# Real and imaginary parts in one matmul in the Fourier stage of a four-stage kernel

### What is the reference?

```python
xf = jnp.fft.rfft2(x.astype(jnp.float32), axes=(1, 2), norm='ortho')
xf = xf.reshape(B, H, Wf, nb, bs)               # H = W = 56, Wf = 29, nb = 8 blocks of bs = 8 channels
xk = xf[:, -km:, :km]                           # km = 29
xr, xi = (jnp.real(xk), jnp.imag(xk))
o1r = jax.nn.relu(einsum('bhwni,nio->bhwno', xr, w1[0]) - einsum(..., xi, w1[1]) + b1[0])
o1i = jax.nn.relu(einsum('bhwni,nio->bhwno', xi, w1[0]) + einsum(..., xr, w1[1]) + b1[1])
o2r = einsum('bhwno,nok->bhwnk', o1r, w2[0]) - einsum(..., o1i, w2[1]) + b2[0]
o2i = einsum('bhwno,nok->bhwnk', o1i, w2[0]) + einsum(..., o1r, w2[1]) + b2[1]
o2r, o2i = softshrink(o2r, 0.01), softshrink(o2i, 0.01)
full = full.at[:, -km:, :km].set(jax.lax.complex(o2r, o2i))   # zeros elsewhere
out = jnp.fft.irfft2(full, s=(H, W), axes=(1, 2), norm='ortho')
return out + x
```

### Which lines change?

In the first transforms the cosine and the sine table stand side by side, so that one matmul gives both products with the real and the imaginary part next to each other along the free axis. After the transform along h the four products (cosine and sine, of the real and of the imaginary part) aren't added there: partitions hold (channel, part) and the free axis holds (cosine, sine), and the first dense layer has a second weight matrix and accumulates two matmuls per output. The turn transposes both parts in one transpose. The transform back along h takes rows of 29 frequencies and columns of (frequency along w, part), with half of the channels in the upper and half in the lower partitions; the last transform adds the cosine and sine products in PSUM with two rounds of matmuls. A bank is now copied by one engine instead of two, the channel halves of the last addition are two instructions, and the clearing of V is gone.

```diff
-DFT_PARTS = [("w_real", KW), ("w_imag", KW), ("h_real", KH), ("h_imag", KH), ("back_h_real", H), ("back_h_imag", H), ("back_w", 64)]
+DFT_PARTS = [("w", 2 * KW), ("h", 2 * KH), ("back_h", 2 * H), ("back_w_cos", 64), ("back_w_sin", 64), ("signs", 2)]
...
-            for w in k["w"]:
-                dve.tensor_scalar(w[C:D, 0:C], w[C:D, 0:C], -1.0, None, ALU.mult)
+            for n in range(2):
+                w = k["w"][0][:, n, C * n:C * n + C]
+                dve.tensor_scalar(w, w, k["tab"][:, SIGNS + n:SIGNS + n + 1], None, ALU.mult)
+            w = k["w"][1]
+            dve.tensor_scalar(w[C:D, 0:C], w[C:D, 0:C], -1.0, None, ALU.mult)
...
-    KWS = [17, KW - 17]
-    LO, HI = 0, 64
+    KW1 = (KW // 2, KW - KW // 2)
+    KP = 32
...
-    STAGE = [("along_w", 4), ("along_h", 2), ("dense1", 2), ("dense2", 2), ("turn", 4), ("back_h", 8), ("back_w", LAST)]
+    W_C, H_KW, TURN_KW, BACK_C = 8, 8, 4, 8
+
+    STAGE = [("along_w", C // W_C), ("along_h", -(-KW // H_KW)), ("dense1", 2), ("dense2", 2), ("turn", -(-KW // TURN_KW)), ("back_h", C // BACK_C), ("back_w", LAST)]
...
-            OWNERS.append({"dense1": ("act",), "dense2": ("dve",), "back_w": ("dve",), "along_h": (("act", "dve")[j % 2],)}.get(name, ("act", "dve")))
+            OWNER.append({"dense1": "act", "dense2": "dve", "back_w": "dve"}.get(name, ("act", "dve")[j % 2]))
...
-        Z = sb("Z", [P, C, KW])
-        S = sb("S", [P, KW, KH])
-        S1 = sb("S1", [P, FREQ])
+
+        Z = sb("Z", [ROW, C, 2, KW])
+        S = sb("S", [P, KW, 2, KH])
+        S1 = sb("S1", [P, KW, KH])
...
-        turned = sb("turned", [P, KW, C])
-        V = sb("V", [P, C, H])
+        turned = sb("turned", [KH, KP, 2, C])
+
+        V = sb("V", [P, C // 2, 2, H])
...
-                for m in range(16):
+                for m in range(W_C):
                     for u in range(2):
                         rows = slice(ROW * u, ROW * u + W)
-                        for lo, part in ((LO, "w_real"), (HI, "w_imag")):
-                            mm = pe.matmul(at[lo + T * u:lo + T * u + T, m * KW:(m + 1) * KW], x[rows, :, 16 * j + m], tabs(part, rows), start=True, stop=True)
+                        mm = pe.matmul(at[T * u:T * u + T, m * 2 * KW:(m + 1) * 2 * KW], x[rows, :, W_C * j + m], tabs("w", rows), start=True, stop=True)
                 mm.then_inc(mm_done, 1)
 
 
             done("along_w")
+            waves = Z[:, :, :, :].rearrange("p c r n -> p (c r) n")
+            for j in range(dict(STAGE)["along_h"]):
+                at = bank("along_h", j)
+                for kw in range(H_KW * j, min(H_KW * j + H_KW, KW)):
+                    m = kw - H_KW * j
+                    mm = pe.matmul(at[:, m * 2 * KH:(m + 1) * 2 * KH], waves[:, :, kw], tabs("h", slice(0, ROW)), start=True, stop=True)
+                mm.then_inc(mm_done, 1)
+
+            done("along_h")
             for j in range(2):
-                at = bank("along_h", j)
-                for m in range(KWS[j]):
-                    for lo, part in ((LO, "h_real"), (HI, "h_imag")):
-                        mm = pe.matmul(at[lo:lo + C, m * KH:(m + 1) * KH], Z[:, :, KWS[0] * j + m], tabs(part), start=True, stop=True)
+                at = bank("dense1", j)[:, 0:KW1[j] * KH]
+                for n in range(2):
+                    mm = pe.matmul(at, wd[0][:, n, :], S[:, half(j), n, :], start=(n == 0), stop=(n == 1))
                 mm.then_inc(mm_done, 1)
...
-            pe.wait_ge(shrunk, 2)
-            for j in range(4):
+            for j in range(dict(STAGE)["turn"]):
                 at = bank("turn", j)
-                for kw in range(8 * j, min(8 * j + 8, KW)):
-                    for lo in (LO, HI):
-                        mm = pe.matmul(at[lo:lo + KH, (kw - 8 * j) * C:(kw - 8 * j + 1) * C], S2[lo:lo + C, kw, :], ident[lo:lo + C, lo:lo + C], start=True, stop=True)
+                pe.wait_ge(shrunk, 1 if TURN_KW * j + TURN_KW <= KW1[0] else 2)
+                for kw in range(TURN_KW * j, min(TURN_KW * j + TURN_KW, KW)):
+                    m = kw - TURN_KW * j
+                    mm = pe.transpose(at[0:KH, m * P:(m + 1) * P], S2[:, kw, :], ident[:, :])
                 mm.then_inc(mm_done, 1)
...
-            for j in range(8):
+            rows_of = turned[:, :, :, :].rearrange("p n r c -> p (n r) c")
+            for j in range(C // BACK_C):
                 at = bank("back_h", j)
-                for m in range(8):
-                    for lo, part in ((LO, "back_h_real"), (HI, "back_h_imag")):
-                        mm = pe.matmul(at[lo:lo + KW, m * H:(m + 1) * H], turned[:, :, 8 * j + m], tabs(part), start=True, stop=True)
+                for m in range(BACK_C // 2):
+                    for side in range(2):
+                        c = C // 2 * side + BACK_C // 2 * j + m
+                        mm = pe.matmul(at[ROW * side:ROW * side + ROW, m * 2 * H:(m + 1) * 2 * H], rows_of[:, :, c], tabs("back_h", slice(0, KH)), start=True, stop=True)
                 mm.then_inc(mm_done, 1)
...
-            for j in range(LAST):
-                at = bank("back_w", j)
-                for u in range(2):
-                    t = H // 2 * u + GT * j
-                    mm = pe.matmul(at[ROW * u:ROW * u + ROW, 0:C * GT], tabs("back_w"), V[:, :, t:t + GT], start=True, stop=True)
-                mm.then_inc(mm_done, 1)
+
+            for jt in range(2):
+                for n, name in enumerate(("back_w_cos", "back_w_sin")):
+                    for side in range(2):
+                        at = bank("back_w", 2 * jt + side)
+                        for u in range(2):
+                            rows, t = slice(ROW * side, ROW * side + ROW), H // 2 * u + 2 * GT * jt
+                            mm = pe.matmul(at[ROW * u:ROW * u + ROW, 0:C // 2 * 2 * GT], tabs(name, rows), V[rows, :, n, t:t + 2 * GT], start=(n == 0), stop=(n == 1))
+                mm.then_inc(mm_done, 2)
...
+            for j in range(LAST):
+                dve.wait_ge(mm_done, FIRST["back_w"] + 2 * (j // 2) + 2)
+                ts, first = slice(GT * j, GT * j + GT), GT * (j % 2)
+                for side in range(2):
+                    cs = slice(C // 2 * side, C // 2 * side + C // 2)
+                    at = ps[:, (FIRST["back_w"] + 2 * (j // 2) + side) % BANKS, 0:C // 2 * 2 * GT].rearrange("p (c t) -> p c t", t=2 * GT)
+                    ins = dve.tensor_tensor(Y[:, ts, cs].rearrange("p t c -> p c t"), at[:, :, first:first + GT], x[:, ts, cs].rearrange("p t c -> p c t"), ALU.add)
+                ins.then_inc(out_by["dve"], 1)
...
-            pool.memset(turned[:, :, :], 0.0).then_inc(cleared, 1)
-            pool.wait_ge(cleared, 1)
-            pool.memset(V[:, :, :], 0.0).then_inc(cleared, 1)
+            pool.memset(turned[:, KW:, :, :], 0.0).then_inc(cleared, 1)
```

More of the change, by code:

```diff
@@ L1757, in fourier_constants @@
     sem = lambda name: signals.enter_context(nc.semaphore(f"fft_{name}"))
-    k = {"tab": buffer("tab", [P, sum(n for _, n in DFT_PARTS)]), "w": [buffer("w1", [P, D]), buffer("w2", [P, D])], "b": [buffer("b1", [P, 1]), buffer("b2", [P, 1])]}
+    k = {"tab": buffer("tab", [P, sum(n for _, n in DFT_PARTS)]), "w": [buffer("w1", [P, 2, D]), buffer("w2", [P, D])], "b": [buffer("b1", [P, 1]), buffer("b2", [P, 1])]}
     loaded, cleared = sem("loaded"), sem("rows_cleared")
     LOADS = 5
+    SIGNS = sum(n for _, n in DFT_PARTS) - 2
     def later(tokens):
         def load(queue):
-            for dst, src in ((k["tab"], "dft"), (k["w"][0], "fourier_w1"), (k["w"][1], "fourier_w2"), (k["b"][0], "fourier_b1"), (k["b"][1], "fourier_b2")):
-                queue.dma_start(dst[:, :], a[src]).then_inc(loaded, 16)
+            for dst, src in ((k["tab"][:, :], "dft"), (k["w"][0][:, :, :], "fourier_w1"), (k["w"][1][:, :], "fourier_w2"), (k["b"][0][:, :], "fourier_b1"), (k["b"][1][:, :], "fourier_b2")):
+                queue.dma_start(dst, a[src]).then_inc(loaded, 16)
             queue.wait_ge(loaded, 16 * LOADS)
@@ L1789, in fourier_stage @@
     T, ROW = 32, 64
-    FREQ = KW * KH
-    HALF = [FREQ // 2, FREQ - FREQ // 2]
-    KWS = [17, KW - 17]
-    LO, HI = 0, 64
+    KW1 = (KW // 2, KW - KW // 2)
+    KP = 32
     BANKS = 8
@@ L1796, in fourier_stage @@
     LAST = H // 2 // GT
-    STAGE = [("along_w", 4), ("along_h", 2), ("dense1", 2), ("dense2", 2), ("turn", 4), ("back_h", 8), ("back_w", LAST)]
-    FIRST, OWNERS = {}, []
+    W_C, H_KW, TURN_KW, BACK_C = 8, 8, 4, 8
+    STAGE = [("along_w", C // W_C), ("along_h", -(-KW // H_KW)), ("dense1", 2), ("dense2", 2), ("turn", -(-KW // TURN_KW)), ("back_h", C // BACK_C), ("back_w", LAST)]
+    FIRST, OWNER = {}, []
     for name, n in STAGE:
-        FIRST[name] = len(OWNERS)
+        FIRST[name] = len(OWNER)
         for j in range(n):
-            OWNERS.append({"dense1": ("act",), "dense2": ("dve",), "back_w": ("dve",), "along_h": (("act", "dve")[j % 2],)}.get(name, ("act", "dve")))
```

(94 more changed lines are left out.)

### What did one profiled run look like?

How to read it: one execution, slowest core, us unless ns; L and a number is a source line. 1 busy time by engine, 2 the same in 40 slices (tenths; PEclk the granted TensorE clock), 3 DMA queues, 4 the chain that set the end, 5 groups by cost and what they waited for, 6 DMA issues and landing times. The chain is left out here.

```text
span 849.6 us, 15663 instructions; the slowest of 8 cores (835.6 to 849.6 us)
## 1 busy us (share of the span) xinstructions
PE 690.5 (81%) x6543; PEld 350.5 (41%) x6543; DVE 536.3 (63%) x875; ACT 336.5 (40%) x716; POOL 149.7 (18%) x69
## 2 busy tenths in 40 slices
PE   7999999999998887999774567688856868862587
PEld 3622332332334666766532443233334323322465
DVE  3535665566544777899928554865684685598324
ACT  3223444444444538566313334155424235602112
POOL 5000000000002002899800000130040040011200
PEclk8759999999999999999986877979999989986559
DMA  3200000000000000000000000000000000000001
GB/s 63 67 14 1 1 1 1 1 2 1 1 1 1 2 2 1 3 3 3 3 1 0 1 2 0 1 0 1 1 1 0 1 0 1 1 0 0 3 2 40
DMA packets 14936, 4.82 MB, mean 6 GB/s; under 512 B 13267, under 2 KB 14867, under 8 KB 14867
## 3 DMA queue, kind: packets, MB, share of 16 engines
q1 hardware_dynamic: 13981, 3.67, 2.0%
q10 hardware_dynamic: 886, 0.16, 0.1%
HBM read 3.02 MB, written 0.80 MB: 5 GB/s over the span
## 5 line engine op out<-in xcount | busy, mean ns | idle before, releaser
L358 DVE TENSOR_REDUCE nl_part<-nl_banks 112x1 f32<-112x448 f32 x196 | 112.7, 619 | 91.9 <-PE nl_banks L202 91.6
L329 ACT ACTIVATE nl_probs<-nl_banks 128x448 f32<-128x448 f32 (+1 forms) x175 | 86.2, 542 | 122.7 <-PE nl_banks L243 122.7
L202 PE MATMUL nl_banks<-nl_phi,nl_theta 32*112 32x448 f32 x392 | 103.7, 619 | 0.0
L234 PE MATMUL nl_banks<-nl_theta,nl_phi 32*128 32x448 f32 (+1 forms) x350 | 98.4, 615 | 0.0
L257 PE MATMUL nl_banks<-nl_probs,nl_g 128*33 128x448 f32 (+1 forms) x350 | 89.1, 570 | 0.0
L925 POOL TENSOR_TENSOR nodes<-tri_area,tri_v2s 128x1792 f32<-128x1792 f32 x20 | 79.7, 4022 | 16.3 <-ACT tri_area L763 9.5
L925 DVE TENSOR_TENSOR tri_area<-tri_area,tri_banks 128x1792 f32<-128x1792 f32 x36 | 71.1, 2014 | 3.4 <-ACT tri_banks L829 3.2
L1280 PE MATMUL gat_banks<-gat_gather,nodes 128*64 128x98 f32 (+1 forms) x448 | 47.5, 364 | 28.4 <-POOL nodes L1485 14.3
L1480 POOL TENSOR_TENSOR nodes<-tokens,gat_rows 128x896 f32<-128x896 f32 x8 | 16.7, 2083 | 257.1 <-DVE tokens L1562 257.1
L1292 PE MATMUL gat_banks<-gat_xg,gat_wqk 128*128 128x480 f32 (+2 forms) x80 | 44.4, 645 | 12.5 <-DVE gat_xg L1511 12.5
L1280 PEld LDWEIGHTS gat_banks<-gat_gather,nodes 128*64 128x64 f32 x448 | 29.3, 166 | 55.6 <-issue 27.7
(11 more groups left out here) (233 smaller groups left out, 1166.9 us busy)
## 6 DMA issues: line engine op xcount, KB each, us to landing
out_dram<-fft_Y SPq DMA_DIRECT2D x8, 98.0 KB
gat_wvp<-in_graph_wvp_dram SPq DMA_DIRECT2D x2, 192.0 KB
nl_x_in<-in_x_dram SPq DMA_DIRECT2D x1, 320.0 KB
nl_x_in<-in_x_dram SPq DMA_DIRECT2D x1, 304.0 KB
nl_x_in<-in_x_dram SPq DMA_DIRECT2D x2, 128.0 KB, 4.1
gat_wqk<-in_graph_wqk_dram SPq DMA_DIRECT2D x1, 256.0 KB
fft_tab<-in_dft_dram SPq DMA_DIRECT2D x1, 146.0 KB, 2.1
tri_wo<-in_L_conv_Wo_dram SPq DMA_DIRECT2D x8, 8.0 KB
```

The lines of the kernel that those rows point to most:

```text
L202: mm = pe.matmul(bank[0:TT, 0:NQ], projected[THETA][r:r + D, q:q + TT], projected[PHI][r:r + D, kc * NQ:(kc + 1) * NQ], start=True, stop=True)
L234: pe.matmul(at_of(c, m), projected[PHI][r:r + D, m * P:m * P + KT[m]], projected[THETA][r:r + D, cols], start=True, stop=False)
L329: act.activation(probs[0:KT[m], i % 4, :], ps[0:KT[m], S_BANKS[i % 3], 0:NQ], ACT.Exp).then_inc(probs_ready, 1)
L358: dve.tensor_reduce(part[:, t, kc:kc + 1], ps[0:TT, BANK[n], 0:NQ], AX.X, ALU.max).then_inc(dve_out, 1)
```

### How fast was the old version?

| | before |
|---|---|
| median of 3 runs | 850.49 us (847.03 to 913.3) |
| profiled execution | 851.36 us |
| its span on the slowest core (core 3) | 849.6 us |
| spans of the 8 cores | 835.6 to 849.6 us |
| TensorE busy (matmul) | 690.5 us, 81% |
| VectorE / ScalarE / GpSimd busy | 536.3 / 336.5 / 149.7 us |
| Fourier stage on core 3 | from 792.07 us to the end |

### What was expected?

The prediction took the last 57.5 us to be TensorE nearly alone, each step waiting for the one before. Its terms, -1 +1.3 +2.8 -1 -0.5 +1, were summed to about +2.5 us: 852.5 us, range 844 to 861.

### Faster or slower?

Change in run time: +0.48%.

The changed kernel took 853.84 us (median; 850.22 to 914.28), against 850.09 us for the kernel before in the same runs. The ratio is 1.0048 with a 95% interval of 1.0031 to 1.0064: half a per cent slower, clear of noise and far under 2%. The longest execution of each kernel is one in which cores of one die ran at a lower granted clock, and the ratio leaves such executions out. The profiled execution took 852.36 us, and its slowest core (core 4) had a span of 849.8 us.

The account below looks back on a forecast made before the run.

Parts of the forecast that it names:

- That only the last 57 us can move: Fourier stage, last 57.5 us of core 3: its steps count in full, nothing before moves; within 2%, chance 0.95.
- Transform along w: First transform, 256 matmuls of 29 columns become 128 of 58: gaps go, streaming grows, 15.0 to about 14 us.
- Transform along h: Second transform, 29 matmuls taking the whole array with 128 columns of weights: 7.2 us becomes 7 to 12.8, likely 8.5.
- the strongest way to a slower kernel: Second transform and transform back: wide weight loads not hidden behind streaming, some 9 us more, ending at 861 us.
- First dense layer: Dense layer after the second transform: two products per output, 3.1 us becomes about 5.9, a sure loss of 2.8.
- Turn: Turn, 6.2 us: keeps its streaming but begins on the first half of the shrunk spectrum, 0.5 to 1.6 us less.
- Transform back along h: Transform after the turn: from 8.8 us to about 8.3.
- back along w: Last transform: opening matmuls about 1.7 us instead of 1.0, VectorE's eight smaller additions about 4 instead of 3.6; 1 us more.

### Why was the prediction right in its sum and wrong in its steps?

**The cause of the measured outcome.** The kernel became 0.5% slower mainly because the transform along h, now made of matmuls with 128 columns of weights, which fill the whole width of the array, takes 13.9 us instead of 7.2. That is more than the first transform gained (5.4 us on the mean of the cores). With this one step split again into two matmuls of 64 columns of weights, side by side in the array, and everything else as changed, it took 7.2 us and the kernel 845.28 us, a ratio of 0.9944 (0.9913 to 0.9974) to the kernel before, against 1.0048 (1.0031 to 1.0064) for the change as it is. A second loss is about half as large: the granted clock fell during the transform back along h. With zero rows added there, which kept it at 1.00, the stage was 3.6 us shorter and the kernel level with the one before (ratio 0.9990, 0.9965 to 1.0015).

**That only the last 57 us can move, and that they move little: right.** 852.5 us was forecast with a range of 844 to 861, and 853.84 was measured. Averaged over the cores the Fourier stage went from 55.7 us to 58.4, so +2.7 us, where +2.5 was forecast. (The terms of the sum give +2.6, which on the 850.49 us of the kernel before is 853.1, half a microsecond above the stated 852.5.) On the slowest cores of the two profiles it is +1.0 us, because the stage before varied between 51.8 and 57.5 us from core to core and after the change only between 58.0 and 59.1. The measured difference is 3.75 us. The stage also began 1.0 us later on the mean of the cores, 788.4 against 787.4 us, in one profile of each; the other changed kernels began it at 786.3 to 789.4, so that is no more than profiles differ. The starts differ by 8.4 us between the cores before and by 7.0 after.

**Transform along w, 15.0 to about 14 us: under-sized.** It took 9.4 us. Two things were missed. First, the 256 matmuls of before were held more by their number than by the columns they stream: a record followed the last one every 29 ns on average on seven of the cores, gaps included, and when the changed kernel issued the two parts singly again, the step took 14.84 us, 29.0 ns a record, with no gap at all. So the gaps fit a limit on the mean pace better than a cost beside the work, which was how they were counted. The limit isn't a fixed one: on core 1 of the kernel before the first 250 records went at 19.4 ns each with no gap among them, and the step took 12.97 us. Second, with 58 columns each, the clock rose from 0.50 to 1.00 some 5 us into the step, on all eight cores, which it did neither before nor with the parts singly. At 0.50 throughout, the step would have taken about 12.4 us, an estimate from the 1.55 us that one of its eight banks took at that clock; so the number of matmuls gave some 2.5 us and the clock some 3. The Trainium skill has a floor that bears on it: "TensorE: Matmul & The Clock Gate", in "Wait — 56ns, not 53.3ns?", says that starts never come closer than about 25 ns however few the columns. By that rule 512 records need at least 12.8 us, an estimate. The averages of 25.3 and 29 ns keep to it; the bursts of the kernel before, at 20.3 and 19.4 ns, go below it, and there the measurement decides. The Trainium skill's page "Runtime: NRT & Kernel Launch", in "Instruction fetch mechanics", says that instructions are fetched in blocks of 256. The gaps of before mostly came every 128 weight loads and 128 matmuls, which agrees, but no run here shows that fetching makes them.

**Transform along h, 7 to 12.8 us, likely 8.5: too low.** It took 13.9 us, above even the upper bound. The likely case took the wide load to be mostly hidden behind the streaming. That is the step that failed: one pass (load and matmul) took 235 ns (3.76 us for 16 records). With the same weights in two column halves, a pair of passes took 120 ns (1.92 us for 16 pairs). That the wide loads aren't hidden was only named as the strongest way to a slower kernel, and for this transform it came true. For the transform back along h, named beside it, it did not: with the clock kept at 1.00 that step took 7.54 us, less than the 8.84 of before. The Trainium skill, "TensorEngine Tiling (Array Packing)", section "Key Properties", states that different tiles of the array can load weights and multiply in parallel; the time of the two halves agrees. "TensorE: Matmul & The Clock Gate" in the Trainium skill, section "LDWEIGHTS (loading the stationary operand)", gives the load as its columns / 1.2 in ns, so 107 ns for 128 columns. By that rule, with 97 ns of streaming added, a pass would take 204 ns, an estimate (the 97 ns are 58/406 of the 0.68 us in which the dense layer streamed 406 columns at a clock of 0.50). The trace has 235 ns with weights 116 bytes apart, and 213 ns (3.41 us for 16 passes, at a clock of 0.50) in the changed kernel with the weights of one frequency side by side in memory, in which the step took 11.75 us and the kernel gained nothing (ratio 1.0042, 1.0007 to 1.0077). The sum of load and streaming is not shown as the mechanism, though. After the change the clock was at 1.00 for the first 1.2 us of this step, and in the run with the first transform's parts issued singly it was at 0.50 from the start; yet the step took 13.87 and 13.86 us. The dense layers streamed 406 columns in 0.68 us at 0.50 and in 0.34 us at 1.00, so streaming added to the load should have made some 0.2 us of difference, an estimate. What makes up the 235 ns stays open.

**First dense layer, +2.8 us: near.** It was 1.9 us, since the clock rose before its end. In the changed kernel with the first transform's parts issued singly, where the clock stayed at 0.50 almost to the end of this layer, it was 2.4 us.

**Turn, 0.5 to 1.6 us less: under-sized.** It fell by 4.2 us on the slowest cores. The overlap with the shrink was there: 12 of 29 transposes, 1.5 us of work, ran before the second half was shrunk. The larger part is the clock, which was at 1.00 during the turn after the change and at 0.50 before on core 3. On core 4 of the kernel before, whose clock was up, the turn took 2.9 us instead of 6.2. That 29 records do the work of 116 gave nothing by itself: together they took 3.5 us at the same clock of 1.00.

**Transform back along h, 0.5 us less, and back along w, 1 us more: too low, +0.4 and +2.6 us.** The clock fell from 1.00 to 0.50 in the middle of the transform back along h and stayed down through most of the last one. With 99 zero rows added to the operands, so that the matmuls use 128 rows again instead of 29, the clock stayed at 1.00: 7.54 us for 9.24 and 3.24 us for 5.68. The mechanism foreseen for the last transform was right: at a clock of 1.00 the matmuls ahead of the first addition took 1.77 us, where 1.7 was forecast and 0.99 was measured before. The prediction read clocks from the rows of the old kernel and kept them for new matmuls.

So the sum came out right by luck, because large errors cancelled: on the slowest cores four steps (along w, both dense layers, the turn) came out some 9 us better than forecast, and three (along h, back along h, back along w) some 8 us worse.

### What carries over to other kernels?

Don't count matmuls or columns alone; ask what limits the pace of each step, which may be the number of instructions, the columns streamed, or the load of the weights. In this kernel joining two small matmuls into one paid where their number set the pace and the joined one still left part of the array to its neighbour (the transform along w). Where the joined one filled all 128 columns (the transform along h), it took nearly twice as long as its two halves, and cost more than the other had saved. Look at the granted clock of every stretch in the new trace: here it changed in steps whose work was the same, once the form of the matmuls in or before them had changed, and it was worth 3.6 us of a 58 us stage.

### What did the runs show that was not expected?

- A busy TensorE lost its clock. In the transform back along h, over 29 rows, it was busy for 2.00 of 2.00 us in each stretch while the clock went from 1.00 to 0.62 and 0.50; over 128 rows, 99 of them zero, it stayed at 1.00. Zero rows were enough.
- The wide passes with weights 116 bytes apart hardly feel the clock: the first bank of the transform along h, with the clock partly at 1.00, took 4.0 us, and the next ones, at 0.50, took 3.76 us. The whole step took 13.87 us after the change and 13.86 us in the run whose clock was at 0.50 from its start.
- In three forms of the first transform a weight load and a matmul took about 29 ns: in bursts with gaps in the kernel before, in an even flow with the parts issued singly at a clock of 0.50, and at the end of the step after the change at a clock of 1.00 (0.92 us for 32 records). One core of the kernel before went faster, 19.4 ns over its first 250 records. What sets the pace stays open.
- After the change each step of TensorE has the same length on all eight cores to 0.2 us, and the clock rises and falls at the same places in each; before, cores differed by up to 5.7 us in the whole stage. What fixes the clock's course there stays open.
